# GpSimd's filler memset behind every gather: 352 columns in place of 16, with the table rows moved into the staging tiles

### Which function is being tuned?

```
xn = _layernorm(x, axis=-1)
feat_src = (feat @ W_n).reshape(N, H, D)             # 8 heads of 32
el = jnp.einsum('nhd,hdt->nht', feat_src, attn_l)
er = jnp.einsum('nhd,hdt->nht', feat_src, attn_r)
em = jnp.einsum('ef,hft->eht', e_pro, attn_m)
left = jnp.einsum('eht,et->eh', el[src], mask)
right = jnp.einsum('eht,et->eh', er[dst], mask)
em_e = jnp.einsum('eht,et->eh', em, mask)
e = (left + right + em_e) / 3.0
e = jnp.where(e > 0, e, NEG_SLOPE * e)
a = softmax of e over the edges of each dst
msg = feat_src[src] * a[:, :, None]
rst = jax.ops.segment_sum(msg, dst, num_segments=N)
...
x = x + _L0_gnn_ref(xn, ...) + _L0_mix_ref(xn[None], ...)[0]
x = x + _L0_ffn_ref(_layernorm(x, axis=-1)[None], ...)[0]
```

### What does the change do?

`rest_n` and `rest_e` get 352 columns, so that each filler memset writes 128x352 floats in place of 128x16. The separate ring `trow` of four rows goes; `trow` is now a view of the sixteen rows of `stage`, which is not otherwise used until the gathers in advance begin. ScalarE waits for a row to be stored before it writes the same place sixteen tiles later, in place of four. GpSimd now waits itself for the store of tile t - 4 before it issues that of tile t.

```
-REST_WIDTH = 16
+REST_WIDTH = 352
 XB = 4
+XR = 16
...
-            trow = early.enter_context(nc.sbuf_tensor("trow", [P, XB, ROW], F32))
...
         stage = sb("stage", [P, 2, C, ROW])
+        trow = stage[:, :, :, :].rearrange("p a c n -> p (a c) n")
         rest = sb("rest_n", [P, REST_WIDTH])
...
                 pool.wait_ge(trow_ok, t * 2 + 1)
-                pool.dma_start(scr["table"][t], trow[:, t % XB, :]).then_inc(table_out[t % XB], 16)
+                if t >= XB:
+                    pool.wait_ge(table_out[t % XB], 16 * (t // XB))
+                pool.dma_start(scr["table"][t], trow[:, t % XR, :]).then_inc(table_out[t % XB], 16)
...
-                if t >= XB:
-
-                    act.wait_ge(table_out[t % XB], 16 * (t // XB))
-                act.mul(trow[:, t % XB, :], ps_row[t % 4][:, 0:ROW], rstd_x[:, t:t + 1]).then_inc(trow_ok, 1)
+                if t >= XR:
+
+                    act.wait_ge(table_out[t % XB], 16 * ((t - XR) // XB + 1))
+                act.mul(trow[:, t % XR, :], ps_row[t % 4][:, 0:ROW], rstd_x[:, t:t + 1]).then_inc(trow_ok, 1)
```

### What did one profiled run look like?

The page is one execution under the profiler, slowest core; times in us unless marked ns, Lnnn a source line. Parts: engine busy times, 40 slices in busy tenths (PEclk is TensorE's granted clock), DMA queues, the critical chain, the costliest instruction groups (busy, mean ns, idle before and its releaser), DMA issues. The chain is left out here.

```text
span 3174.8 us, 76534 instructions
## 1 busy us (share of the span) xinstructions
PE 2885.1 (91%) x21350; PEld 2382.2 (75%) x21351; DVE 2638.3 (83%) x4799; ACT 1697.6 (53%) x5754; POOL 1846.8 (58%) x3341
## 2 busy tenths in 40 slices
PE   8997589998999998989999999998499999999999
PEld 5565377777777777777777777776388888888899
DVE  5576699998999998989989899998587777777776
ACT  5552256665666665666666666665443333333343
POOL 3878788888888888888888888886000000000000
PEclk9998899999999999999999999999799999999999
DMA  8678976766777666666767677675210000000000
GB/s 303 202 243 298 313 201 198 207 197 199 204 213 208 202 203 197 200 204 201 206 195 206 197 212 207 198 206 134 89 58 28 21 22 21 22 21 18 18 23 11
DMA packets 275944, 500.39 MB, mean 158 GB/s; under 512 B 80679, under 2 KB 177474, under 8 KB 269008
## 3 DMA queue, kind: packets, MB, share of 16 engines
q0 software_dynamic: 85456, 282.69, 30.6%
q1 hardware_dynamic: 190336, 215.88, 21.5%
HBM read 410.81 MB, written 87.57 MB: 157 GB/s over the span
## 5 line engine op out<-in xcount | busy, mean ns | idle before, releaser
L949 POOL DMA_INDIRECT gat<-scratch_table,idx x1360 | 1320.0, 971 | 240.2 <-issue 235.0
L1302 PE MATMUL ps_s<-msg,oh 128*128 128x272 f32 x4000 | 1032.6, 407 | 106.0 <-ACT tmp L1015 54.8
L1302 PEld LDWEIGHTS ps_s<-msg,oh 128*128 128x128 f32 x4000 | 745.7, 194 | 255.6 <-ACT tmp L1015 108.1
L1024 ACT ACTIVATE acc<-acc,sc 128x33 f32<-128x33 f32 x2000 | 458.7, 340 | 223.8 <-DVE acc L1138 222.1
L1592 ACT ACTIVATE h<-ps_h,fsh,fsc 128x512 f32<-128x512 f32 (+1 forms) x416 | 290.8, 750 | 511.9 <-PE ps_h L1805 511.9
L1150 DVE TENSOR_TENSOR msg<-gat,ps_m 128x2048 f32<-128x2048 f32 x250 | 559.5, 2279 | 0.0
L1545 POOL DMA_DIRECT2D out<-y x13 | 9.8, 758 | 903.4 <-DVE y L1759 903.4
L1015 ACT ACTIVATE tmp<-ps_s,sc 128x33 f32<-128x33 f32 x2000 | 384.4, 304 | 17.2
L1004 ACT CAST oh<-ps_o 128x1024 f32<-128x1024 bf16 x250 | 259.1, 1036 | 141.7 <-PE ps_o L1241 141.7
L1635 DVE CAST h_hi<-h 128x1024 fp32r<-128x1024 f32 (+1 forms) x208 | 137.3, 660 | 204.7 <-ACT h L1592 204.5
L1163 DVE TENSOR_TENSOR_SCAN runm<-penr,ps_e 16x1024 f32<-16x1024 bf16 x125 | 284.4, 2275 | 12.8
(11 more groups left out here) (224 smaller groups left out, 5330.3 us busy)
## 6 DMA issues: line engine op xcount, KB each, us to landing
d16r<-scratch_dst SPq DMA_DIRECT2D x250, 256.0 KB
scratch_acc<-acc SPq DMA_DIRECT2D x250, 136.0 KB
scratch_ahead<-stage SPq DMA_DIRECT2D x26, 1152.0 KB, 4.9
gat<-scratch_ahead POOLq DMA_DIRECT2D x26, 1152.0 KB
edge<-in_edge SPq DMA_DIRECT2D x250, 88.0 KB
gat<-scratch_table,idx POOLq DMA_INDIRECT x1360
scratch_table<-trow POOLq DMA_DIRECT2D x49, 144.0 KB, 4.3
xq<-in_xT SPq DMA_DIRECT2D x7, 896.0 KB, 10.9
```

Of the source, the lines that this page charges most:

```text
L949: pool.indirect_dma_start(out=gat[:, s, c, :], out_offset=None, in_=scr["table_rows"], in_offset=bass.IndirectOffsetOnAxis(ap=rows[:, at:a ...
L1024: act.mul(acc[:, new, cols], acc[:, old, cols], sc[:, j, 0, h:h + 1]).then_inc(scaled, 1)
L1302: last = pe.matmul(ps_s[j][:, 0:SUMS], oh[:, s, j, c, :], msg[:, 2 * (s % 2) + j, c, :], start=(c == 0), stop=(c == C - 1), skip_group_che ...
```

### What were the times without the change?

| | us |
|---|---|
| measured, median of 3 (3167.21 to 3177.53) | 3169.17 |
| the profiled execution, its own time | 3176.46 |
| its span | 3174.8 |
| storing the table, GpSimd L413 | 16 to 84 |
| gathers in advance, GpSimd L427 | 86 to 361 |
| edge phase gathers, GpSimd L949 | 375 to 2206 |
| MLPs | about 2300 to 3175 |

### Did it help?

The kernel now needs 12.9% more time.

The changed kernel takes 3583.52 us (median, 3582.23 to 3585.71) against 3173.71 us for the kernel before in the same comparison: a ratio of 1.1295, 95% interval 1.1283 to 1.1308, 410 us slower. The prediction was 3315 us, with 3235 to 3575 as its range.

The account below looks back on a forecast made before the run. The prediction took GpSimd's issue of gathers to bound the edge phase. It summed 3169 + 141 (edge phase) + 15 (node phase) - 8 (deeper ring) to about 3317 us, and predicted 3315 us, range 3235 to 3575.

Parts of the forecast that it names:

- GpSimd's issue of gathers set the pace: Edge phase: 1408 gathers with memsets, near 1.28 us each, fill its 1830 us, so any time a memset adds reaches the end.
- the longer memset at 0.39 us: GpSimd's filler memset: at 0.84 ns a column, 352 columns should take 0.39 us in place of 0.13.
- The step that failed: Between memset and gather: the 0.18 us gap is issue running beside the memset, so only 0.08 us, perhaps 0.10, sticks out.
- 141 us for the edge phase: Edge phase: 1408 gathers, each delayed 0.10 us by the wider memset, add 141 us.
- 15 us for the node phase: Node phase: 208 gathers at 0.10 us make 21 us, of which some 15 us reach the end.
- one instance: Trace before: a memset that took 0.30 us had its gather 0.31 us after its start, as short ones do.
- The other reading: Between memset and gather: the gap isn't hidden, 0.26 us is added each time, and the time is near 3570 us.
- 8 us for the deeper ring: Table rows: ScalarE is freed early, but GpSimd keeps four stores in flight; 8 of its 54 us of waiting come back.
- 0.02 us at each gather: GpSimd's memset: disturbance by VectorE perhaps raises what sticks out at each gather from 0.08 to 0.10 us.

### Why the prediction missed: the gap behind the memset did not hide the longer one

**What bounds.** The prediction had GpSimd's issue of gathers set the pace of the edge phase, and whatever a filler memset adds to the distance between gathers go to the end of the run. That was right. 366.5 us were lost in that phase, and 1408 gathers x (1.52 - 1.26) us from one to the next are 366 us. GpSimd has no wait for a free slot in either kernel, while TensorE's wait for gathered rows grew from 39 to 228 us.

**What the memset costs.** The prediction priced the longer memset at 0.39 us, from two other memsets in the trace (204 ns at 128 columns, 418 at 384). That was good: its median is 405 ns and its mean in the edge phase 425.

**The step that failed.** The prediction took the gap of 0.18 us between memset and gather to be issue that runs beside the memset, so that only 0.39 - 0.31 = 0.08 us, rounded up to 0.10 for disturbance, would be added at each gather. Its terms were 141 us for the edge phase and 15 us for the node phase. The measured addition is 0.26 us at each gather: 366.5 us in the edge phase and about 54 in the node phase. With the memset at 192 columns, 0.27 us and so well below the 0.31, the gap behind it was still 0.16 us, the cadence 1.39 us and the time 3371.97 us, 211 above the 3161.13 us of the same kernel with 16 columns; had the gap hidden it, the two would agree.

The prediction leaned on one instance, a memset of 16 columns with a record of 0.30 us whose gather began 0.31 us after it. Just ahead of it the same trace has the opposite:

```profile
1007.59 0.38 POOL L141 MEMSET rest_e<- 128x16 f32 x1
```

The gather behind this memset has a record of 1.20 us in place of 0.95, and from the memset's start to the gather's end 1.51 us went by, exactly 0.38 + 0.18 + 0.95, as in series. The whole trace before is as divided. In it 100 memsets of 16 columns with a gather right behind them took 0.28 to 0.40 us, and every one of these gathers has its start 0.30 to 0.32 us after the memset's, even where the memset had not ended. Behind 31 of them the gather ended 1.25 to 1.29 us after the memset's start, as behind a short memset; behind the other 69 it ended after 1.41 to 1.60 us. None of the longer memsets, of 192 and of 352 columns, has its gather so early. How such records of stretched short memsets are made up stays open; they do not tell what a memset does that is long by its columns.

**The other reading.** The prediction also named the case that the gap hides nothing, with 0.26 us added each time, and set it near 3570 us. That was the right one: 1616 x 0.26 = 420 us, less the gain from the table, gives 3173.7 + 420 - 11, about 3583 us, and 3583.5 was measured. The range, up to 3575 us, ended 9 us short of it, and its middle was built on the wrong reading.

**What does hide.** What hides is a memset as short as the one of 16 columns. Without any memset gathers stood 0.30 us apart, from the end of one to the start of the next; with 16 columns it was 0.31 (0.13 memset, 0.18 gap), with 192 columns 0.43 (0.27 and 0.16), with 352 columns 0.57 (0.41 and 0.16). These four medians fit the larger of 0.30 us and the memset plus 0.16, to 0.01 us; the stretched records above do not all follow it, and no width between 16 and 192 columns was run. By this fit the first 0.14 us of a memset are free and each further column costs its 0.8 ns at every gather. Taking the memset out of the kernel before altogether gave only 23 us (3149.38 us).

**The table rows in the staging tiles.** The prediction gave back 8 us for the deeper ring. With that part of the change alone, the memset still at 16 columns, the kernel took 3161.13 us, a ratio of 0.9966 (0.9954 to 0.9979) to the kernel before: 11 us. The first gather in advance starts 7 us earlier. Right, and small.

**Interference with VectorE.** The prediction allowed 0.02 us at each gather for it. The mean memset of 352 columns stands 20 ns above its median, against 13 ns at 16 columns, so this was no more than the prediction had. With the memset's 352 columns written on one partition the kernel took 3525.87 us, 58 us less than on 128. About 39 us of that is that the memset itself is 24 ns shorter. About 17 us more came with less disturbance between the engines: `ohT`, a `tensor_scalar` of 1024 columns on VectorE, fell from a mean of 629 ns back to 518. The Trainium skill, "SBUF — State Buffer", section "Who interferes with whom", says that VectorE and GpSimd share a pair of ports, that a `tensor_scalar` may take it in a two-port mode, and that whoever issues first holds it for the whole instruction. The traces agree in part: the mean of ohT is 508 ns with the short memset and 629 with the long one, its longest record 727 and 1040 ns, while VectorE's scans stayed at 2275 ns. But beside a memset of 381 ns on one partition the mean is 518 ns and the longest record 777, and a hold for the whole instruction would stretch it there nearly as much as beside 405 ns on 128. So here the number of partitions written counts too, and why stays open.

**The main cause.** GpSimd's instruction stream was already the bottleneck, and the wider memset lengthened every turn of it by 0.26 us, 1408 times in the edge phase (366.5 us) and 208 times in the node phase (+54 us of gathers, less 11 us for the earlier table; 42 measured). Width 16 against 352, all else the same, is 3161.1 against 3583.5 us, and 192 columns lie between them at 3372.0.

### What carries over to other kernels?

An engine that never waits for a buffer, while others wait for what it delivers, sets the pace, and what one of its repeated instructions gains in length is best counted in full unless a run shows it hidden. Whether a gap hides work is better read from many records, split by how they end, than from one. Where one instance points one way and its neighbour the other, both readings belong in the range. A short run at one width in between settles it. A gap labelled as issue can change when the instruction before it changes: here it was 0.30 us behind a gather, and 0.16 to 0.18 behind a memset.

### What did the hardware show that I had not expected?

A memset of 352 columns on one partition takes nearly as long on GpSimd as on 128: 381 against 405 ns. From 192 to 352 columns it is (405 - 273) / 160 = 0.83 ns a column. The Trainium skill, "GPSIMD Engine Reference", section 3.1, puts a loop body that is bound by the read or write port at 1.03 cycles an element, which at 1.2 GHz is an estimate of 0.86 ns; the traces agree closely.

The granted clock of TensorE fell with the waits. A window of 500 us in the kernel before, and then the same in the changed one (busy us and count of PE, PEld, DVE, ACT and POOL, then clock, DMA share, GB/s):

```profile
1100.00:1600.00 500.00, 459.86 (x4089) 376.62 (x4088) 465.14 (x750) 319.76 (x1300) 431.22 (x778) 0.98 0.69 201
```

```profile
1100.00:1600.00 500.00, 423.41 (x3470) 338.95 (x3468) 401.85 (x638) 269.81 (x1094) 445.87 (x647) 0.90 0.60 170
```

TensorE did 15% less in the window, yet was busy for only 8% less. Its granted clock has two levels, 2.4 and 1.2 GHz, and a mean of 0.90 in the window says that part of it ran at the lower one; TensorE now stands idle for up to 9.2 us waiting for gathers. Its most frequent matmul by time, `ps_s` of 272 columns, went from a mean of 407 ns to 437 over the run. In all it was busy 3046.1 us against 2885.1 for the same 21350 matmuls. This is a consequence and not the cause: the growth of GpSimd's own memsets, gathers and idle time, which hold nothing of TensorE, is 418.5 of the 421.3 us.
